# Weighing half of the second expert's rows on ScalarE in the last stage of a graph and mixture-of-experts layer

## What was changed

In each batch, VectorE still does the multiply-adds of the first expert for all four tiles, and of the second expert for tiles 0 and 1. Tiles 2 and 3 of the second expert are multiplied by their weights in place by ScalarE, two operations of 128 columns, and VectorE then adds both tiles to `x2_all` in one operation of 256 columns, which waits for a new semaphore. On ScalarE the weighing of a period's batches stands behind the gelu of the batch after, and the loop over the gelus is written out.

```diff
-            with act.Fori(EARLY // 2, NB // 2) as half:
-                for q in range(2):
-                    shared_gelu(2 * half + q, (q + NK) % 2, False)
+            def weigh(b):
+                r = b % RING
+                act.wait_ge(gathered[r], 16 * (b // RING + 1))
+                for t in range(T // 2, T):
+                    last = act.activation(yg[:, r, t, 0], yg[:, r, t, 0], ACT.Copy, scale=keep[:, b, T + t:T + t + 1])
+                last.then_inc(weighed, 1)
+
+            shared_gelu(EARLY, side(EARLY), False)
+            for i in range(NB - EARLY):
+                if EARLY + i + 1 < NB:
+                    shared_gelu(EARLY + i + 1, side(EARLY + i + 1), False)
+                for n in adds(i):
+                    weigh(n)
...
                 for k in range(2):
                     if k == 1:
                         dve.wait_ge(sh_add, 2 * T * b + T)
-                    for t in range(T):
+                    for t in range(T if k == 0 else T // 2):
                         a = x2_all[:, b, t * D:(t + 1) * D]
                         dve.scalar_tensor_tensor(out=a, in0=yg[:, r, t, 1 - k], scalar=keep[:, b, k * T + t:k * T + t + 1], in1=a,
                                                  op0=ALU.mult, op1=ALU.add).then_inc(sh_add, 1)
+                a = x2_all[:, b, T // 2 * D:T * D].rearrange("p (t d) -> p t d", d=D)
+                dve.wait_ge(weighed, b + 1)
+                dve.tensor_tensor(a, a, yg[:, r, T // 2:T, 0], ALU.add).then_inc(sh_add, T - T // 2)
```

More of the change, by code:

```diff
@@ L203, in build @@
         xcb_in, out_saved, gathered = [sem(f"xcb_in{r}") for r in range(XCB)], sem("out_saved"), [sem(f"gathered{r}") for r in range(RING)]
-        sh_up, sh_h, sh_split, sh_down, sh_comb, sh_add = (
-            sem("sh_up"), sem("sh_h"), sem("sh_split"), sem("sh_down"), sem("sh_comb"), sem("sh_add"))
+        sh_up, sh_h, sh_split, sh_down, sh_comb, sh_add, weighed = (
+            sem("sh_up"), sem("sh_h"), sem("sh_split"), sem("sh_down"), sem("sh_comb"), sem("sh_add"), sem("weighed"))
         TABLES = 15
```

## What the kernel has to compute

```python
x = x + gnn(layernorm(x), adj)              # 16 x 512 x 128, float32
z = layernorm(x)
shared = gelu(z @ W1s + b1s) @ W2s + b2s
topw, topi = top_k(softmax(z @ Wr), 2)
topw = topw / sum(topw)
routed = sum over the two experts e of  topw[e] * (gelu(z @ W1p[e] + b1p[e]) @ W2p[e] + b2p[e])
x = x + shared + routed
```

## The kernel as it stood

| what | value |
|---|---|
| time, median of 3 runs | 583.09 us (582.51 to 585.88) |
| profiled execution: time, span | 583.45 us, 581.6 us |
| VectorE busy over the span | 491.7 us (85%) |
| ScalarE busy over the span | 392.3 us (67%) |
| VectorE weighted adds, line 1056, one of 128 columns | 345 ns, 128 of them, 35.9 us busy from 505 us on |
| VectorE splits, line 926, from 505 us on | 12 of them, 27.5 us busy |
| VectorE shared sums, line 931, from 505 us on | 12 of them, 8.2 us busy |
| ScalarE gelu passes, lines 575 and 576, from 504 us on | 31.1 and 31.3 us busy, 12.8 us idle before them |

### Its profile

The page is one execution under the profiler, slowest core; times in us unless marked ns, Lnnn a source line. Parts: engine busy times, 40 slices in busy tenths (PEclk is TensorE's granted clock), DMA queues, the critical chain, the costliest instruction groups (busy, mean ns, idle before and its releaser), DMA issues.

```text
span 581.6 us, 17441 instructions
## 1 busy us (share of the span) xinstructions
PE 492.1 (85%) x4748; PEld 384.6 (66%) x4749; DVE 491.7 (85%) x1512; ACT 392.3 (67%) x938; POOL 344.8 (59%) x338
## 2 busy tenths in 40 slices
PE   1788788898888888847589999999999999899882
PEld 1465556666666555623478999999999997567562
DVE  1388889888889888878938999999999998499997
ACT  2677677767767775549546777777777776787771
POOL 5222677877778887767407777777777777300000
PEclk9998899999999999877899999999999999999998
DMA  8556565565555563524352333333233211289822
GB/s 262 164 180 202 150 209 183 185 181 181 181 187 193 186 206 121 184 91 129 90 163 72 104 88 87 95 95 91 85 91 100 73 58 51 62 260 298 275 56 73
DMA packets 85114, 83.49 MB, mean 144 GB/s; under 512 B 8188, under 2 KB 65298, under 8 KB 85074
## 3 DMA queue, kind: packets, MB, share of 16 engines
q1 hardware_dynamic: 76370, 65.32, 37.3%
q0 software_dynamic: 8704, 17.67, 9.1%
HBM read 52.26 MB, written 26.95 MB: 136 GB/s over the span
## 4 chain that ended last, share of the span: by engine, by line
PE 49%; DVE 21%; issue 11%; ACT 9%; POOL 6%; DMA 2%; SPq 1%; DVEq 1%; ACTq 1%; POOLq 0%
PE ps L1360 10%; PE ps L1344 5%; PE ps L1346 5%; PE ps L1363 5%; PE ps L1345 5%; PE ps L1196 5%; POOL expert_rows L472 5%; DVE x_all L1056 3%; PE ps L1332 3%; DVE h_lo L926 2%; DMA adj_sb<-in_adj_dram 2%; PE ps L1223 2%; DVE work L694 2%; ACT h_hi L576 2%; ACT xc L567 2%
## 5 line engine op out<-in xcount | busy, mean ns | idle before, releaser
L493 POOL DMA_INDIRECT expert_out<-y_sb,dest x135 | 153.0, 1133 | 66.3 <-DVE y_sb L1103 36.1
L472 POOL DMA_INDIRECT expert_rows<-xr,idx x128 | 138.0, 1078 | 54.4 <-issue 34.8
L640 ACT ACTIVATE adj_sb<-ps,b 128x256 f32<-128x256 f32 (+1 forms) x284 | 108.3, 465 | 62.5 <-PE ps L1346 47.4
L1360 PE MATMUL ps<-w,h_hi 128*128 x540 | 93.3, 273 | 0.6 <-issue 0.2
L1076 DVE TENSOR_TENSOR h_lo<-adj_sb,h_hi 128x1024 f16<-128x1024 f32 (+1 forms) x71 | 83.3, 1174 | 2.4
L1344 PE MATMUL ps<-xb,w 128*128 128x256 f16 (+1 forms) x284 | 75.9, 268 | 4.0 <-DVE x_all L931 1.6
L1346 PE MATMUL ps<-xb,w 128*128 128x256 f16 (+1 forms) x284 | 75.8, 268 | 0.0
L1345 PE MATMUL ps<-xb,w 128*128 128x256 f16 (+1 forms) x284 | 75.6, 267 | 0.0
L1363 PE MATMUL ps<-w,h_lo 128*128 x540 | 75.4, 219 | 0.0
L1223 PE MATMUL ps<-work 128*128 128x128 f32 x512 | 64.7, 288 | 1.7 <-issue 1.4
L1223 PEld LDWEIGHTS ps<-work 128*128 128x128 f32 x512 | 61.8, 201 | 2.7 <-issue 2.6
(11 more groups left out here) (182 smaller groups left out, 1176.3 us busy)
## 6 DMA issues: line engine op xcount, KB each, us to landing
adj_sb<-in_adj_dram SPq DMA_DIRECT2D x16, 1024.0 KB
work<-expert_rows SPq DMA_DIRECT2D x64, 130.0 KB, 2.2
work<-in_x_dram SPq DMA_DIRECT2D x32, 256.0 KB
work<-expert_out SPq DMA_DIRECT2D x16, 512.0 KB, 5.2
x_all<-work SPq DMA_DIRECT2D x16, 256.0 KB, 3.5
xn_t<-xc SPq DMA_DIRECT2D x16, 256.0 KB, 5.6
xcb<-xn_t SPq DMA_DIRECT2D x16, 256.0 KB, 3.7
out_dram<-x_all SPq DMA_DIRECT2D x16, 256.0 KB, 2.5
```

The source lines that it names most:

```text
L472: pool.indirect_dma_start(rows, bass.IndirectOffsetOnAxis(ap=idx[:, p, j:j + 1], axis=0), xr[:, p, j % T].bitcast(I32), None).then_inc(sca ...
L493: pool.indirect_dma_start(ytok, bass.IndirectOffsetOnAxis(ap=dest[:, 2 * k + h:2 * k + h + 1], axis=0), y_sb[:, k % SAVES, h], None, bound ...
L640: last = act.activation(h_sb[:, q, c, 0:n], ps[:, 2 * q + c // 2, (c % 2) * BLK:(c % 2) * BLK + n], ACT.Gelu, bias=b1[:, bass.ds(e * FC + ...
L1360: pe.matmul(ps[:, 4 + q, 2 * s * D:2 * (s + 1) * D], h_hi[:, q, c, s * P:(s + 1) * P], w, start=(c == 0 and s == 0), stop=False)
```

## Timing with the edit

The kernel needs nearly the same time, 0.38% less.

The changed kernel takes 581.61 us (median of 20 runs, 578.85 to 588.56), the kernel before 583.82 us in the same comparison (20 runs, 582.11 to 587.37). The ratio is 0.9962 with a 95% interval of 0.9945 to 0.998, which is 1.2 to 3.2 us off. The profiled execution took 580.7 us with a span of 578.9 us.

A forecast was written before the change was run, and what follows sets the result against it. From 504 us on, VectorE was taken almost to set the pace. Gains of 1.2 us over three cycles and 0.6 in the last three batches, against 0.4 of delay, gave -1.4 us: 581.7 us, between 579.8 and 584.3.

The forecast's parts named there:

- The saving per batch: VectorE's adds in the last stage: two multiply-adds (0.56 us) go, one 256-wide add comes; about 0.2 us saved per batch.
- The 256-wide add: New VectorE add in each batch: about 0.42 us long, about 0.35 us with the overlap of successive operations.
- The part that does not reach the end: In the last stage's cycles, a 10.65 us chain stays; only the double add beside it shrinks, about 0.4 us per cycle.
- the path from a split through TensorE and a gelu to the split two later: Second chain in each last-stage cycle: claimed to stay at 10.65 us, causing VectorE's 0.52 us wait once a cycle.
- The tail: The last three batches, added back to back at the end of the stage: claimed to gain 0.6 us.
- ScalarE's copies: Two 128-wide copies per batch on ScalarE, 0.285 us each, 2.3 us a cycle: claimed to mostly fill its waits.
- The first wait: Start of the last stage: first weighing waits for the first gathered batch ahead of a gelu; 0.4 us of delay.
- small waits of VectorE: From 504 us on, VectorE claimed gap-free except waits on ScalarE's gelu: 1.14 us at the start, 0.52 once a cycle.
- The strongest way to a slower kernel: Copies cost 0.57 us, ScalarE needs 18.9 us a cycle against 17.9: about 587 us; slower by over 1% given 0.04.

## Afterwards

### Why the prediction was right

The forecast was 581.7 us, a gain of 1.4 us out of the last stage alone, in a range of 579.8 to 584.3. The time is 581.61 us, a ratio of 0.9962 (0.9945 to 0.998) to 583.82 us. The main cause in the stage is the one that was forecast: VectorE's weighted adds became shorter, and somewhat over half of the 3.0 us that they save reaches the end. With everything of the change but the shorter adds, the stage took 75.30 us in the trace; with them 73.46. Of these 1.84 us, 1.71 lie where the adds are on the path. Not all of the measured gain is theirs, as the last point below says.

The stage runs from the start of VectorE's first split (its subtraction between a gelu and the second matmuls) to the end of its last shared sum. A cycle is the stretch from one split to the third after it, with four batches of adds in it.

- **The saving per batch**, put at about 0.2 us, is 0.19: a batch of adds takes 2.03 us in place of 2.22. The 256-wide add was put at 0.42 us and is 0.42. The page "VectorE: DVE Perf Modes" of the Trainium skill gives a formula for a float32 add in its section on the errata, by which 256 columns would be an estimated 424 ns; the mean of the trace, 419 ns, agrees within about 1%.
- **The part that does not reach the end.** The prediction said that the path from a split through TensorE and a gelu to the split two later stays at 10.65 us, and so only 0.4 us a cycle would be gained. The path is 10.65 us after the change too, and the rest of the first cycle, with two batches of adds in it, went from 7.25 to 6.87. The three cycles of 17.90, 18.03 and 17.90 us became 17.52, 17.54 and 17.53, in sum 1.24 us where 1.2 was forecast. VectorE's waits ahead of the splits grew by 1.52 us in sum over the stage: 1.01 at the ends of the three cycles, which is this path, and 0.51 ahead of the third split, where the first weighing waits. When 16 of the 48 second matmuls were taken off that path and as many of the same size put where they delay nothing, the waits inside the cycles vanished, and the difference between old and new adds rose to 0.67 to 0.69 us a cycle, of 0.76 that VectorE saves in one. That path is thus shown to take the part that is lost in the cycles.
- **The tail**, three batches added back to back, was put at 0.6 us and is 0.57: from the last split to the end of the last sum 10.29 us before, 9.72 after.
- **ScalarE's copies** were put at 0.285 us each, inside its waits; they take 0.29, and its wait for TensorE in the stage fell from 12.8 to 3.4 us. With the copies made and their results unused, a cycle was 17.91 us, the same as with the loop written out and no copies.
- **The first wait**, for the first gathered batch ahead of a gelu, was put at 0.4 us. Between the two profiled kernels it is 0.33 us: from the first split to the third 10.82 us before, 11.15 after. Measured against the written-out loop without copies (10.70 us) it is 0.45 us, and with the copies made but unused it was 0.58.
- **Readings that were off.** The prediction named only small waits of VectorE from 504 us on, 1.14 us at the start and 0.52 a cycle. There was also one of 2.27 us ahead of the second split, and the middle cycle had 0.65. The first is 2.28 us after the change, so the sum did not suffer.
- **What the sum left out.** The terms of the stage add up to 0.33 - 1.24 - 0.57 = -1.48 us, and the forecast was -1.4. The medians differ by 2.2 us (1.2 to 3.2). The prediction said nothing of ScalarE's loop being written out. That alone took 0.21 us out of the stage, so the weighing and the shorter adds together give 1.27 of the 1.48. The kernel with only the loop written out ran at a ratio of 0.9973 (0.9952 to 0.9995), or about 1.5 us under the kernel before. In its trace and in that of the changed kernel the stretch from 284 to 301 us, long before the changed code, is about 0.6 us shorter than before (15.44 and 15.42 us against 16.06). There VectorE waits for TensorE, whose granted clock averaged 0.54 in that work before and 0.75 with the loop written out. All five kernels traced with the loop written out show it (VectorE waits 1.70 to 1.78 us there), and none of the three with the loop (2.34 to 2.52 us); each was traced in one execution. The Trainium skill's page "TensorE: Matmul & The Clock Gate" calls the clock monitor's window, in its part on the clock gate, "free-running — it doesn't reset when your kernel starts", by which such a moment could be chance; no run here varies the start alone. Why the written-out loop goes with it stays open. So about 1.3 of some 2.1 us that the traces show were forecast for the right reason. That the forecast lies within 0.1 us of the median is luck: it was made from a first median of 583.09 us, 0.7 us under that of the longer comparison, and this hid what the sum left out.

The strongest way to a slower kernel, copies as dear as a 512-wide gelu at 0.57 us, did not occur: they cost half of that. Its 18.9 us of ScalarE's work in a cycle comes to 18.8 when it is worked out again, 14.20 us of gelus and eight copies.

### What to carry to other kernels

When work moves off the engine that is busy almost all the time, look in the timeline for the waits that this engine still has: each of them can mark a second path that stays as long as it was, and what is saved beside that path does not reach the end. Here the adds saved 0.19 us a batch, 3.0 us in all; the stage became 1.5 us shorter, 0.2 of it by the loop, and the forecast of this could be read from four rows. Split a small measured gain by an experiment for each edit of the change, the form of a loop too, and compare the stage inside the traces, since what lies ahead of it differs between executions by more than the gain.

### What the runs showed of the hardware that was not expected

Taking a third of the second matmuls away made a cycle longer, from 17.90 to 18.55 us with the old adds, while TensorE's granted clock fell from 1.00 to a mean of 0.91 in it. For about 3 us of the first cycle it stood at 0.50, 1.2 of 2.4 GHz, after a pause of TensorE of 2.70 us; before, the pause at this place was 1.81 us and the clock held. With matmuls that nobody needs put in their place the clock held and the cycle was 17.32 us.

The mean granted clock of a whole execution differs between executions of one and the same kernel. Of the changed kernel's 20 runs, the three fastest, at 578.85 to 579.53 us, had 0.976; the ten from 580.16 to 582.66 us all had 0.967.

In eight traces, each of another kernel but with the same code up to the last stage, the first shared sum begins between 283.90 and 289.10 us. That spread of 5.2 us is more than twice the gain of the change.
